# Down-projection weight casts: from two engines taking turns to one

**Trace summary.** How to read it: one execution, slowest core, us unless ns; L and a number is a source line. 1 busy time by engine, 2 the same in 40 slices (tenths; PEclk the granted TensorE clock), 3 DMA queues, 4 the chain that set the end, 5 groups by cost and what they waited for, 6 DMA issues and landing times.

```text
span 3393.3 us, 33471 instructions; the slowest of 8 cores (3378.8 to 3393.3 us)
## 1 busy us (share of the span) xinstructions
PE 2526.5 (74%) x12224; PEld 1164.1 (34%) x12224; DVE 940.1 (28%) x1972; ACT 1047.3 (31%) x1614; POOL 63.2 (2%) x117
## 2 busy tenths in 40 slices
PE   2986666666666667559239999988856999998882
PEld 0433333333333333224014444433323444433330
DVE  0023333333333333322442222211124222221113
ACT  0133343343333333320333333322222333331221
POOL 1000000000000000000000000000001000000001
PEclk9998887888888888769669999989988999998986
DMA  7510000001010000223132222211213222211113
GB/s 127 87 25 13 13 13 13 13 13 19 13 19 13 13 13 1 101 36 62 6 44 79 77 75 75 74 57 52 61 18 119 75 78 79 75 62 59 53 50 56
DMA packets 46115, 163.92 MB, mean 48 GB/s; under 512 B 5888, under 2 KB 6016, under 8 KB 45952
## 3 DMA queue, kind: packets, MB, share of 16 engines
q1 hardware_dynamic: 29808, 103.04, 11.3%
q0 software_dynamic: 16144, 58.73, 8.7%
HBM read 193.21 MB, written 8.39 MB: 59 GB/s over the span
## 4 chain that ended last, share of the span: by engine, by line
PE 59%; DVE 14%; ACT 13%; issue 8%; DMA 3%; DVEq 2%; ACTq 1%; POOL 0%; POOLq 0%; SPq 0%
PE OPp L768 15%; PE SB L690 13%; PE SB L693 13%; ACT AWa L388 6%; ACT AWa L404 5%; PE OPp L437 4%; PE SB L213 3%; PE SB L584 3%; DVE AWa L369 3%; PE SB L283 2%; DVE AWa L426 2%; PE PTa L414 2%; DVE wbf L751 2%; PE SB L361 2%; DVE AWa L381 1%
## 5 line engine op out<-in xcount | busy, mean ns | idle before, releaser
L690 PE MATMUL SB<-AWa,wbf 128*128 128x512 bf16 x2048 | 778.8, 380 | 105.2 <-DVE wbf L669 52.6
L693 PE MATMUL SB<-AWa,wbf 128*128 128x512 bf16 x2048 | 778.7, 380 | 0.0
L768 PE MATMUL OPp<-AXa,wbf 128*128 128x512 bf16 x2048 | 498.1, 409 | 107.9 <-DVE wbf L751 98.2
L283 PE MATMUL SB<-AXa,wbf 128*128 128x512 bf16 x2048 | 537.1, 422 | 1.5 <-ACT AZa L227 1.5
L388 ACT ACTIVATE AWa<-AWa,negm 128x512 f32<-128x512 f32 (+1 forms) x320 | 214.1, 670 | 718.6 <-DVEq L383 718.6
L768 PEld LDWEIGHTS OPp<-AXa,wbf 128*128 128x128 bf16 x2048 | 210.6, 104 | 395.5 <-issue 191.7
L690 PEld LDWEIGHTS SB<-AWa,wbf 128*128 128x128 bf16 x2048 | 200.9, 98 | 349.2 <-issue 109.1
L283 PEld LDWEIGHTS SB<-AXa,wbf 128*128 128x128 bf16 x2048 | 220.5, 108 | 291.1 <-issue 113.1
L693 PEld LDWEIGHTS SB<-AWa,wbf 128*128 128x128 bf16 x2048 | 200.9, 98 | 243.0 <-issue 2.7
L709 DVE SCALAR_TENSOR_TENSOR AXa<-SB,usc_s,gsb 128x512 bf16<-128x512 f32 x128 | 96.1, 751 | 654.9 <-ACT gsb L704 654.9
L414 PE MATMUL PTa<-ident,AWa 128*128 128x128 bf16 x832 | 74.7, 234 | 270.6 <-ACT AWa L404 270.4
(11 more groups left out here) (78 smaller groups left out, 1479.3 us busy)
## 6 DMA issues: line engine op xcount, KB each, us to landing
stg<-wgu SPq DMA_DIRECT2D x128, 512.0 KB, 3.4
stg<-wd SPq DMA_DIRECT2D x64, 512.0 KB, 3.9
wbf<-wqkv POOLq DMA_DIRECT2D x48, 512.0 KB, 5.1
AXa<-xkv POOLq DMA_DIRECT2D x16, 512.0 KB, 29.0
AXa<-xq POOLq DMA_DIRECT2D x1, 8192.0 KB, 25.5
wbf<-wout POOLq DMA_DIRECT2D x16, 512.0 KB, 5.5
yt<-AZa POOLq DMA_DIRECT2D x32, 256.0 KB, 3.8
mbc<-m_row SPq DMA_DIRECT2D x4, 256.0 KB, 11.2
```

The source lines that it names most:

```text
L283: e.matmul(SB[:, b * 512:(b + 1) * 512], wbf[wb_i][:, dc * 128:(dc + 1) * 128], Xbkv[:, dc * 2048 + tc * 512: dc * 2048 + tc * 512 + 512], ...
L690: e.matmul(SB[:, gb:gb + 512], wbf[sg_][:, dc * 128:(dc + 1) * 128], rr, start=(dc == 0), stop=(dc == NDC - 1)))
L693: e.matmul(SB[:, ub:ub + 512], wbf[su_][:, dc * 128:(dc + 1) * 128], rr, start=(dc == 0), stop=(dc == NDC - 1)))
L768: e.matmul(OPp[:, ob: ob + 512], wbf[q % 4][:, (ic % 16) * 128:(ic % 16) * 128 + 128], Hbuf[:, ic * 512:(ic + 1) * 512], start=(ic == 0), ...
```

**Starting point.**

| | before |
|---|---|
| median time of 3 runs | 3393.58 us |
| the profiled execution's own time | 3394.83 us |
| its span, slowest core | 3393.3 us |
| PE busy | 2526.5 us (74%) |
| ACT busy | 1047.3 us (31%) |
| DVE busy | 940.1 us (28%) |
| down projection matmuls (line 768), PE busy | 498.1 us |
| PE idle just before them | 107.9 us, of it 98.2 us ended by DVE casts (line 751), 9.7 us by ACT casts (line 745) |
| mean granted TensorE clock of the slowest core | 0.875 |

**Computes.**

```python
def _dequant(wq, scale):
    return (wq.astype(jnp.float32) - 128.0) * scale[:, None]
...
# x: (4, 2048, 2048); gate_w, up_w: (8192, 2048); down_w: (2048, 8192)
x = _layernorm(x + attn(x))
g = jnp.einsum('bsh,ih->bsi', x, _dequant(gate_w, gate_scale))
u = jnp.einsum('bsh,ih->bsi', x, _dequant(up_w, up_scale))
h = jax.nn.silu(g) * u
x = _layernorm(x + jnp.einsum('bsi,hi->bsh', h, _dequant(down_w, down_scale)))
```

**Patch.** All four casts of a down step are now ACT activations; DVE keeps only the eviction of each step. Sizes, buffers, transfers, their order, and the matmuls stay as they are. The casts of the gate and up weights are not touched.

```diff
                     for qq in range(2):
                         q = half * 2 + qq
-                        eng = "scalar" if q % 2 == 0 else "vector"
-                        W(eng, dW, h_dma)
-                        need(eng, f"wbf{q}")
-                        if eng == "scalar":
-                            I("scalar", eS, lambda e, half=half, qq=qq, q=q: e.activation(
-                                wbf[q][:], stg4[half][:, qq * 2048:(qq + 1) * 2048],
-                                AF.Identity, bias=c128[:]))
-                            toks.append((eS, eS.n))
-                            used(f"stg4{half}a", eS)
-                        else:
-                            I("vector", eV, lambda e, half=half, qq=qq, q=q: e.tensor_scalar_add(
-                                wbf[q][:], stg4[half][:, qq * 2048:(qq + 1) * 2048], -128.0))
-                            toks.append((eV, eV.n))
-                            used(f"stg4{half}b", eV)
+                        W("scalar", dW, h_dma)
+                        need("scalar", f"wbf{q}")
+                        I("scalar", eS, lambda e, half=half, qq=qq, q=q: e.activation(
+                            wbf[q][:], stg4[half][:, qq * 2048:(qq + 1) * 2048],
+                            AF.Identity, bias=c128[:]))
+                        toks.append((eS, eS.n))
+                        used(f"stg4{half}{'a' if qq == 0 else 'b'}", eS)
```

**After the run.** The kernel now needs 1.4% less time.

The changed kernel takes 0.9855 of the time before, with a 95% interval of 0.9826 to 0.9884: about 49 us less. Its six executions at the usual clock took 3345.2 to 3349.1 us, with 3346.4 us in the middle. The kernel before had seven, from 3387.3 to 3417.2 us, with 3393.6 us in the middle; between the two middle values lie 47 us. Executions in which the cores of one die ran at a clearly lower granted clock are left out of all times here, which is why some kernels have only one or two.

A forecast was written before the change was run, and what follows sets the result against it. PE was taken to bound the down stages, standing still between steps for DVE's eviction and two casts. Shorter gaps save 28 us, entries cost 8 (net 20 less), and the clock saves 8: 3366 us, range 3335 to 3379.

The forecast's parts named there:

- What bounded the stage: In the down stages PE stands still 3.27 us between steps for DVE's eviction and both casts; 30 gaps, 98.2 us.
- The new gap: Between down steps: 0.1 us to ACT, 2.0 cast, 0.25 to PE, so 2.35 us; 28 us less over 30 gaps.
- The cost at the two entries: At the two entries into a down stage ACT runs four casts instead of two: 3.9 us more each, 8 together.
- The clock: After each gap, matmuls at 1.2 GHz cost about 1.7 us again; shorter gaps were counted to save 8 us.
- The way to the slower side: Every gap stays near 3.2 us because ACT starts quarter 3 late; only the 8 us at entries remain, 3402 us.

**Why the prediction was right in kind, and where its sum was too small.**

The prediction had the direction and the mechanism; the time, 3366 us with a range of 3335 to 3379, was inside the range and 20 us too high (3346.4 us measured). The main cause of the gain is the length of PE's gap between two down-projection steps, which fell from 3.27 to 2.24 us and was paid for twice: 31 us of idle time went (30 gaps of 1.03 us), and 20 us that matmuls had lost at the lower clock level went with it.

- **What bounded the stage.** It was said that PE waits for a chain on DVE, eviction and then both casts, because program order keeps the first of them behind the eviction. That holds. With the casts left on their engines and only that one cast moved ahead of the eviction in DVE's order, the gap was 2.14 us and the kernel took 3337.6 us in one execution and 3359.1 to 3362.2 us in three in which two cores had a slightly lower clock, against 3392.9 to 3421.8 us for the kernel before on the same chip.
- **The new gap.** It was put at 2.35 us (0.1 to start, 2.0 of cast, 0.25 to PE); it measured 2.24. The step to PE had been read off the entry, as 0.25 us. At a step boundary the cast ends at 2240.56 and PE starts at 2240.71, 0.15 us later. Over 30 gaps this made 31 us of gain for the 28 forecast.
- **The cost at the two entries.** It was put at 3.9 us each, since ACT runs all four casts behind the last Silu. PE's wait rose from 4.87 to 8.55 us, 3.7 us each, 7.4 in all.
- **The clock.** This is the term that was mis-sized. The prediction saw that each gap cost about 1.7 us again at 1.2 GHz, put it at 13 us if one gap in four escaped and at 51 us if all did, and counted 8 us, about one gap in six. No row stood behind that share; it was a guess. One in two escaped: 15 of 30 steps took 13.97 us and 15 took 15.66. Before, the 30 steps took about 15.33 or 15.66 us, together 45 us (not 51) over 30 times 13.97; after, 25 us are left of that, so 20 us were gained.
- **The sum.** 30.9 us of gap and 20.1 of clock, 7.4 lost at the entries, and 1.6 less in the two first steps of the stages (33.56 us together before, 31.95 after, though these differ from core to core) make 45 us. Measured were 47 between the middle executions and 49 by the ratio (0.9855), with an interval of 39 to 59 (0.9826 to 0.9884). The sum lies inside it.
- **The way to the slower side** was that ACT would start the last quarter late. It did not: ACT casts quarter 3 0.1 us after PE frees its buffer, and its 8 us of casts fit into a step of 16 to 18 us.

That gap length is the cause, and not the engine that does the casts, is shown from both sides. With 1 us of extra ACT work before the last cast, all casts still on ACT, the gap was 3.28 us and the kernel took 3399.4 and 3403.5 us, with a third execution at 3425.2: no gain left (1.0015, 0.9953 to 1.0077). That the second payment is for PE standing still, and not for the distance between two steps, is shown by filling the gap. With 12 extra matmuls in each gap of the kernel before, which shorten no chain, every step behind a gap took 13.97 us and the kernel 3343.9 and 3344.5 us. With 8 of them in the gaps of the changed kernel, it took 3321.4 us, in one execution.

The change moves simple arithmetic from the engine that does it in 1.22 us to one that takes 2.00. The Trainium skill, "ScalarE: Activation LUTs", section "Rules for kernel authors", advises the other way: add and multiply belong on VectorE, which is faster per element. The trace agrees that VectorE is faster, here for a cast from bytes to bf16. The run with the reordered DVE program bears on the advice: its chain ends 0.1 us sooner and PE's wait at the entries stays 4.87 us, but its times do not show it to be faster than the change. The change wins over the kernel before because the slower engine had nothing else in the chain.

**What to carry to other kernels.**

When a buffer has no second copy, look at what stands in the releasing engine's program between "the last reader is done" and "the buffer is full again", and take out all that need not be there, first by order and only then by moving work to another engine. Where PE stands still for 2 or 3 us between bursts, price the gap with the clock: compare the length of a burst behind the gap with the same burst run through at the upper level (15.66 against 13.97 us for 64 matmuls here). If the gap can't be closed, a few matmuls in it that nothing waits for can be worth as much as shortening it by a third: 49 us (3392.9 to 3343.9) against 47 to 49 us here, and 71 us (3392.9 to 3321.4, one execution) with both.

**What the runs showed of the hardware.**

- The granted clock's answer to a gap is not steady at one gap length. Behind gaps of 3.27 us every step lost time, on the profiled core 1.36 or 1.69 us each. Behind gaps of 2.24 us it was 15 steps of 30, nearly by turns, each by 1.69 us; behind gaps of 2.14 us, 17 of 30. With 0.5 or 0.7 us of idle time none did. What decides which of two equal gaps pays is not seen in these runs, nor is the gap length at which no step would.
- The loss need not start with the burst. In the changed kernel's step that begins at 2256.92 us (15.66 us long) the first weight loads come at the upper rate, and those 0.42 us apart begin at 2257.52. In the kernel before, the 15.66 us step that begins at 2243.28 has them from 2244.66 on, and the 15.34 us step that begins at 2449.89 has them from its start.
- Extra matmuls cost nothing visible in the executions timed here, though they raised the work of PE: the kernel before with 360 more of them was 49 us faster.
